# Expert units of 128 rows beside units of 256: one decoder layer on one core

## The chip, the core and the metric

The kernel runs on one core of a Trainium2 chip. Its engines run beside each other and meet through semaphores: TensorE (PE in the profile, its weight loads PEld), VectorE (DVE), ScalarE (ACT), GpSimd (POOL) and SyncE (SP). The metric is the device time of one execution in microseconds.

## The reference

Eight sequences of 256 rows of 512 numbers pass an attention block with its FFN, a WKV recurrence and a mixture of 16 experts with a shared expert. The change concerns the mixture:

```
scores = sigmoid(x @ gate_w.T)
_, topk_idx = top_k(scores + expert_bias, 4)
combine[t, e] = scores of the 4 chosen experts, divided by their sum, else 0
out = sum over e of combine[:, e] * ((silu(x @ wg[e].T) * (x @ wu[e].T)) @ wd[e].T)  + shared(x)
```

There are T = 2048 rows, 16 experts, four chosen per row, so 8192 (row, expert) pairs; wg and wu have 256 x 512, wd has 512 x 256 numbers.

## The kernel before

Everything is fp32, computed from two halves of each operand (a rounded one and the rest) in three products: each matrix product is three passes of matmuls (`PASSES`). ScalarE makes the rounded half, VectorE subtracts it for the rest.

**Routing.** VectorE turns the counts of each expert into places in a list. The list has RU = 47 units of UT = 256 rows (UR = 2 chunks of 128): enough for any routing, since each expert may leave one unit partly filled. `places()` holds these steps, `hots` builds one-hot rows that TensorE multiplies into the list, `lists()` converts it. Lists of units an expert does not need point at row numbers behind the output's 2048, and are computed all the same.

**Units.** A unit g belongs to one expert. GpSimd gathers its x rows (`fetch_x`, two DMAs of 128 rows of 2 KB) and the expert's weights (`fetch_w`, one DMA of 128 rows of 12 KB into one of RING = 4 buffers). Where the unit's expert is that of unit g - 4, which used the same buffer, all but 16 rows of the fetch are dropped. The order of units is such that each ring buffer walks through the sorted units. TensorE turns x (`turn`), multiplies W1 (gate and up) as the loaded side with x as the streaming side of 256 columns (`first_layer`, 48 matmuls), which gives the hidden values already turned; ScalarE applies silu, VectorE multiplies gate and up (`hidden`), both halve the product; TensorE multiplies it with W2 (`down`, 12 matmuls of 512 columns); ScalarE scales by the routing weight (`results`); GpSimd adds the rows to the output in memory by an indirect DMA that accumulates, two per unit.

**Order.** Every engine walks through slots g = 0 to 46. The slots overlap: slot g holds `turn(g+2)`, `first_layer(g+1)`, `down(g)` on TensorE; W2's half of g+1, x and W1 of g+2, the gate of g+1, the results of g on ScalarE; the same on VectorE, and fetches of g+4 and the stores of g on GpSimd. Each engine takes its instructions in order. Three waits matter: `set_y_at(g)` on VectorE and `results(g)` on ScalarE wait until the stores of unit g - 2 have landed, since their buffers are reused, and GpSimd's stores of g wait until those of g - 1 have landed, since two additions to the same output row must not overlap:

```
pool.wait_ge(y_stored[1 - g.par], 16 * UR * (g.turn + g.par)).then_inc(pool_passed, 1)
for h in range(UR):
    pool.wait_ge(y_made, UR * g.n + (h + 1)).then_inc(pool_passed, 1)
    pool.indirect_dma_start(out, bass.IndirectOffsetOnAxis(y_at[:, g.par, h:h + 1], 0),
                            y[:, g.par, h, :], None, compute_op=ALU.add)\
```

In the profile the tiles of this stage begin with `m_`: `m_w_raw` the fetched weights, `m_w_halves`, `m_xT_halves` and `m_hidden_halves` the halves, `m_g_ps` and `m_d_ps` the products of the two layers, `turns_ps` the turned x, `m_y_rows` the results. Weights are W1 (128x2048) and W2 (128x1024).

## Time and profile before

| | us |
|---|---|
| median of three runs | 1461.92 (1458.82 to 1463.59) |
| profiled execution | 1466.89 |
| its span, first to last instruction | 1465.1 |
| expert stage, first gather (996.7) to the end | 468.4 |
| TensorE busy over the span | 1339.7 (91%) |
| VectorE, ScalarE, GpSimd busy | 948.1, 645.0, 670.8 |
| mean granted TensorE clock | 0.954 |

The profiled execution's own time contains its span and 1.8 us around it. Busy shares are averages over stages with different limits: attention and FFN fill the time up to some 900 us, then the routing, in which VectorE is the busiest, and from 1006 us the 47 expert units. A granted clock of 1 is TensorE's full 2.4 GHz, 0.5 its lower level of 1.2 GHz.

### The profile page before, as it was taken

What the parts mean: (1) busy time and instruction counts of PE and PEld (TensorE: products, weight loads), DVE (VectorE), ACT (ScalarE), POOL (GpSimd) and SP (SyncE); (2) the same over time, 40 slices, a digit from 0 to 9 for tenths busy, and PEclk for the clock granted to TensorE, in tenths of its full rate; (3) what the DMA queues carried; (4) which work ended last, traced back from release to release, by engine and by line L of the source; (5) the groups of instructions that cost most, each with busy time, mean ns of one, the idle gap of its engine ahead of it and who ended that gap; (6) DMA issues with size and microseconds to landing.
All of it is one profiled execution on the core that took longest, in us unless ns stands there. A gap on an engine that the chain in (4) does not pass through costs nothing.

```text
span 1465.1 us, 22616 instructions
## 1 busy us (share of the span) xinstructions
PE 1339.7 (91%) x8176; PEld 1165.7 (80%) x8176; DVE 948.1 (65%) x1402; ACT 645.0 (44%) x994; POOL 670.8 (46%) x483
## 2 busy tenths in 40 slices
PE   6999999998559999999999977977999999999994
PEld 5888888887447877877778866866999999999994
DVE  6445444453244748889889999885666666666662
ACT  4222221222054535645554532113666666666662
POOL 2323342233243534444434411014888877777873
PEclk9999999999677999999999978898999999999997
DMA  6000000000032323333232300243677687877784
GB/s 233 16 15 14 14 0 14 14 0 0 0 105 76 126 101 109 107 110 121 86 130 101 101 29 28 88 158 117 153 139 170 135 242 174 200 170 171 146 229 67
DMA packets 50250, 146.97 MB, mean 100 GB/s; under 512 B 10034, under 2 KB 10290, under 8 KB 46900
## 3 DMA queue, kind: packets, MB, share of 16 engines
q0 software_dynamic: 27824, 81.95, 24.1%
q1 hardware_dynamic: 22372, 64.30, 12.7%
q8 instruction: 34, 0.56, 0.2%
q14 instruction: 20, 0.16, 0.0%
HBM read 154.46 MB, written 33.03 MB: 128 GB/s over the span
## 4 chain that ended last, share of the span: by engine, by line
PE 46%; DVE 16%; issue 4%; DMA 3%; POOL 2%; ACT 1%; POOLq 0%; DVEq 0%; ACTq 0%
PE m_g_ps L2217 15%; PE k_g_ps L1534 9%; PE k_d_ps L1546 8%; PE m_d_ps L2230 7%; DVE k_bb_sb L1226 3%; PE turns_ps L2203 2%; DMA out<-m_y_rows_sb,m_y_at_sb 2%; PE turns_ps L1556 1%; PE k_d_ps L1629 1%; POOL m_x_rows_sb L1873 1%; DVE k_ek_sb L1256 1%; DVE k_aa_sb L1234 1%; ACT k_ek_sb L1073 1%; DVE k_ev_sb L1356 1%; DVE k_hidden_halves_sb L1372 1%
## 5 line engine op out<-in xcount | busy, mean ns | idle before, releaser
L2217 PE MATMUL m_g_ps<-m_xT_halves_sb,m_w_halves_sb 128*128 128x256 f32 x2256 | 283.0, 285 | 0.0
L2217 PEld LDWEIGHTS m_g_ps<-m_xT_halves_sb,m_w_halves_sb 128*128 128x128 f32 x2256 | 274.5, 192 | 0.2 <-issue 0.2
L1900 POOL DMA_INDIRECT out<-m_y_rows_sb,m_y_at_sb x94 | 181.0, 1926 | 65.2 <-issue 35.1
L1534 PE MATMUL k_g_ps<-k_cols_halves_sb,k_w_halves_sb 128*128 128x512 f32 x768 | 190.1, 405 | 6.9 <-DVE k_hidden_halves_sb L1372 5.5
L1546 PE MATMUL k_d_ps<-k_w_halves_sb,k_hidden_halves_sb 128*128 128x512 f32 x768 | 189.1, 400 | 0.0
L1534 PEld LDWEIGHTS k_g_ps<-k_cols_halves_sb,k_w_halves_sb 128*128 128x128 f32 x768 | 149.3, 196 | 40.9 <-issue 7.5
L1546 PEld LDWEIGHTS k_d_ps<-k_w_halves_sb,k_hidden_halves_sb 128*128 128x128 f32 x768 | 144.8, 192 | 32.6 <-issue 3.5
L531 PE MATMUL proj_ps<-attn_w_halves_sb,hT_halves_sb 128*128 128x512 f32 x576 | 142.8, 402 | 2.7 <-DVE hT_halves_sb L372 2.5
L966 POOL TENSOR_TENSOR k_w_halves_sb<-k_w_raw_sb,k_w_halves_sb 128x1024 fp32r<-128x1024 f32 x34 | 82.2, 2417 | 136.5 <-ACT k_w_halves_sb L1027 136.5
L2230 PE MATMUL m_d_ps<-m_w_halves_sb,m_hidden_halves_sb 128*128 128x512 f32 x564 | 136.8, 392 | 0.0
L1873 POOL DMA_INDIRECT m_x_rows_sb<-xn_rows,m_x_at_sb x94 | 102.7, 1092 | 72.8 <-DVE m_x_at_sb L2027 42.7
L531 PEld LDWEIGHTS proj_ps<-attn_w_halves_sb,hT_halves_sb 128*128 128x128 f32 x576 | 107.6, 190 | 29.3 <-DVE attn_w_halves_sb L473 2.9
L2230 PEld LDWEIGHTS m_d_ps<-m_w_halves_sb,m_hidden_halves_sb 128*128 128x128 f32 x564 | 103.0, 188 | 19.5
L220 POOL TENSOR_TENSOR qk_rows_sb<-rot_cos_sb,rot_sin_sb 128x512 f32<-128x512 f32 x32 | 40.9, 1278 | 161.8 <-DVE rot_sin_sb L386 161.8
L1986 DVE TENSOR_TENSOR m_w_halves_sb<-m_w_raw_sb,m_w_halves_sb 128x2048 fp32r<-128x2048 f32 x47 | 107.6, 2289 | 2.6 <-ACT m_w_halves_sb L1923 2.3
L1991 DVE TENSOR_TENSOR m_w_halves_sb<-m_w_raw_sb,m_w_halves_sb 128x1024 fp32r<-128x1024 f32 x47 | 57.6, 1225 | 79.4 <-ACT m_w_halves_sb L1929 79.4
L971 POOL TENSOR_TENSOR k_w_halves_sb<-k_w_raw_sb,k_w_halves_sb 128x1024 fp32r<-128x1024 f32 x33 | 84.5, 2560 | 32.1 <-ACT k_w_halves_sb L1033 32.1
L1923 ACT ACTIVATE m_w_halves_sb<-m_w_raw_sb 128x2048 fp32r<-128x2048 f32 x47 | 90.4, 1923 | 11.3 <-DMA m_w_raw_sb<-moe_w,m_w_at_sb 11.3
L1883 POOL DMA_INDIRECT m_w_raw_sb<-moe_w,m_w_at_sb x47 | 65.9, 1402 | 59.2 <-issue 58.9
L1949 ACT ACTIVATE m_hidden_halves_sb<-m_hidden_sb 128x512 fp32r<-128x512 f32 x47 | 29.7, 632 | 141.1 <-DVE m_hidden_sb L2007 141.1
L225 POOL TENSOR_TENSOR norm_small_sb<-norm_small_sb,minus_half_sb 128x32 f32<-128x32 f32 x8 | 43.5, 5440 | 87.0 <-DVE norm_small_sb L419 87.0
L1039 ACT ACTIVATE k_g_ps<-k_g_ps,k_fc_b_sb 128x512 f32<-128x512 f32 x64 | 42.3, 661 | 63.7 <-PE k_g_ps L1534 63.2
(264 smaller groups left out, 2382.3 us busy)
## 6 DMA issues: line engine op xcount, KB each, us to landing
k_w_raw_sb<-ffn_w SPq DMA_DIRECT2D x64, 512.0 KB, 3.6
xin_sb<-x SPq DMA_DIRECT2D x8, 512.0 KB, 3.5
k_x_sb<-x SPq DMA_DIRECT2D x8, 512.0 KB, 4.2
k_vT_sb<-ctx SPq DMA_DIRECT2D x8, 512.0 KB, 3.5
xn_rows<-k_xn_rows_of_batch_sb SPq DMA_DIRECT2D x8, 512.0 KB, 3.0
out<-acc SPq DMA_DIRECT2D x16, 256.0 KB, 2.3
acc<-attn_w SPq DMA_DIRECT2D x3, 1024.0 KB, 13.8
k_w_raw_sb<-moe_w SPq DMA_DIRECT2D x3, 512.0 KB, 3.8
```

The source lines that it names most:

```text
L531: last = pe.matmul(bank, hT[:, i, st, k, :], whl[:, j, w, k, :], start=(n == 0 and k == 0), stop=(n == 2 and k == KC - 1))
L966: pool.tensor_tensor(w1h[:, par, 1, :], raw1[:, :], w1h[:, par, 0, :].bitcast(F32), ALU.subtract).then_inc(w1_lo, 1)
L971: pool.tensor_tensor(w2h[:, par, 1, :], raw2[:, :], w2h[:, par, 0, :].bitcast(F32), ALU.subtract).then_inc(w2_lo, 1)
L1534: last = pe.matmul(gps[:, c, :], w1(par, x, k, c), cols[:, y, k, bass.ds(j * TB, TB)], start=(m == 0 and k == 0), stop=(m == 2 and k == KC ...
L1546: last = pe.matmul(dps[:, t, :], hh[:, par, x, c, t * P:(t + 1) * P], w2(par, y, c), start=(e == 0 and m == 0 and c == 0), stop=(e == FS - ...
L1873: pool.indirect_dma_start(xr[:, g.par, h, :], None, xn, bass.IndirectOffsetOnAxis(x_at[:, g.par, h:h + 1], 0))\
L1883: pool.indirect_dma_start(raw[g.ring][:, :], None, w_rows_of, bass.IndirectOffsetOnAxis(w_at[:, g.ring, :], 0), bounds_check=(NE + 1) * P ...
L1900: pool.indirect_dma_start(out, bass.IndirectOffsetOnAxis(y_at[:, g.par, h:h + 1], 0), y[:, g.par, h, :], None, compute_op=ALU.add)\
L1923: act.activation(w1h[:, g.par, 0, :], raw[g.ring][:, 0:W1], ACT.Copy).then_inc(w1_hi, 1)
L1986: dve.tensor_tensor(w1h[:, g.par, 1, :], raw[g.ring][:, 0:W1], w1h[:, g.par, 0, :].bitcast(F32), ALU.subtract).then_inc(w1_lo, 1)
L2217: last = pe.matmul(gps[:, g.par, part, c, :], w1h[:, g.par, i, w:w + P], xh[:, g.par, j, k, :], start=(m == 0 and k == 0), stop=(m == 2 an ...
L2230: last = pe.matmul(dps[:, h, :], hh[:, g.par, i, c, h * P:(h + 1) * P], w2h[:, g.par, j, c * D:(c + 1) * D], start=(m == 0 and c == 0), st ...
```

## The change

The list is now made of chunks of 128 rows: LR = (8192 + 16 x 127) // 128 = 79 instead of 94. The 47 units are 32 pairs of 256 rows (`PAIRS`) and, after them, 15 singles of 128 rows (`SINGLES`). An expert's chunks go two by two into pairs; its odd one goes into a single, counted from the last single back. Pairs that do not fit into 32 fill singles from the first one on. In a single, the first layer has x (128 rows) as the loaded side and streams W1's 256 columns, so the hidden values come out in rows: after the product of gate and up, TensorE turns them (`turn_hidden`, two matmuls with the identity), ScalarE and VectorE halve them from PSUM (`turned_hidden_first`, `turned_hidden_rest`), and `down` has 6 matmuls. In a single, one gather and one scatter-add are issued instead of two. `TAIL` grows from 5 to 19, so units from 26 on are written out and not in the loop. `rows_ahead` and `stored` replace the counts with factor UR in all waits. `places()` gets steps for the odd chunks.

```diff
-RU = (B * S * TOPK + NE * (UT - 1)) // UT
-LR = RU * UR
+LR = (B * S * TOPK + NE * (P - 1)) // P
+SINGLES = NE - 1
+PAIRS = (LR - SINGLES) // UR
+RU = PAIRS + SINGLES
...
+                self.alone = self.known and self.n >= PAIRS
+                self.rows = 1 if self.alone else UR
...
             def slot(g):
                 if (g + 1).exists:
                     w2_first(g + 1)
+                if g.alone:
+                    turned_hidden_first(g)
                 if (g + 2).exists:
                     x_first(g + 2)
                     w1_first(g + 2)
                 if (g + 1).exists:
                     gated(g + 1)
-                    hidden_first(g + 1)
+                    if not (g + 1).alone:
+                        hidden_first(g + 1)
...
+                if g.alone:
+                    for part in range(2):
+                        for m, (i, j) in enumerate(PASSES):
+                            for k in range(KC):
+                                w = (part * KC + k) * I
+                                last = pe.matmul(gps[:, g.par, part, 0, :], xh[:, g.par, j, k, 0:P],
+                                                 w1h[:, g.par, i, w:w + I],
+                                                 start=(m == 0 and k == 0), stop=(m == 2 and k == KC - 1))
+                        last.then_inc(first_up, IC)
+                    return
...
+            def turn_hidden(g):
+                pe.wait_ge(hid_made, g.n + 1)
+                pe.wait_ge(hid_lo, g.n - 1)
+                for c in range(IC):
+                    last = pe.transpose(turned_hidden(g)[:, c, :], hid[:, 0, c * P:(c + 1) * P], ident[:, :])
+                last.then_inc(hid_turned, 1)
...
                 down(g)
+                if (g + 1).alone and (g + 1).exists:
+                    turn_hidden(g + 1)
...
+                step(lambda: dve.tensor_reduce(odd[:, :], over[:, :, :, 0], AX_X, ALU.add))
...
+                step(lambda: dve.tensor_scalar(odd_move[:, :], odd[:, :], float(-P), float(P * (LR - 1)),
+                                               ALU.mult, ALU.add))
...
+                step(lambda: dve.tensor_tensor(pick[:, 0, :, :], rank[:, :, :],
+                                               bcast(units[:, :].rearrange("p (e o) -> p e o", o=1),
+                                                     [P, NE, NT]), ALU.is_ge))
...
+                step(lambda: dve.tensor_tensor(rank[:, :, :], rank[:, :, :], pick[:, 0, :, :], ALU.add))
```

TensorE at the end of the program, before: the turn of x for the last unit, its first layer, then the second layers of the last two units.

```order
L2203 MATMUL turns_ps<-identity,m_x_rows_sb 128x128 x8
L2217 MATMUL m_g_ps<-m_xT_halves_sb,m_w_halves_sb 128x256 x48
L2230 MATMUL m_d_ps<-m_w_halves_sb,m_hidden_halves_sb 128x512 x12
L2217 MATMUL m_g_ps<-m_xT_halves_sb,m_w_halves_sb 128x256 x48
L2230 MATMUL m_d_ps<-m_w_halves_sb,m_hidden_halves_sb 128x512 x24
```

After:

```order
L2275 MATMUL turns_ps<-identity,m_x_rows_sb 128x128 x4
L2289 MATMUL m_g_ps<-m_w_halves_sb,m_xT_halves_sb 128x256 x24
L2319 MATMUL m_d_ps<-m_w_halves_sb,m_hidden_halves_sb 128x512 x6
L2308 MATMUL m_g_ps<-identity,m_hidden_sb 128x128 x2
L2289 MATMUL m_g_ps<-m_w_halves_sb,m_xT_halves_sb 128x256 x24
L2319 MATMUL m_d_ps<-m_w_halves_sb,m_hidden_halves_sb 128x512 x6
L2308 MATMUL m_g_ps<-identity,m_hidden_sb 128x128 x2
L2319 MATMUL m_d_ps<-m_w_halves_sb,m_hidden_halves_sb 128x512 x6
```

A single has 24 and 6 matmuls, and behind each second layer stands the turn of the next unit's hidden values, which waits for VectorE's product.

ScalarE in one slot near the end, before: W2's rounded half, x, W1's, the gate, the hidden values, the results.

```order
L1929 ACTIVATE m_w_halves_sb<-m_w_raw_sb 128x1024
L1936 ACTIVATE m_xT_halves_sb<-turns_ps 128x4x128 x2
L1923 ACTIVATE m_w_halves_sb<-m_w_raw_sb 128x2048
L1943 ACTIVATE m_gate_sb<-m_g_ps 128x512
L1949 ACTIVATE m_hidden_halves_sb<-m_hidden_sb 128x512
L1957 ACTIVATE m_y_rows_sb<-m_d_ps,m_list_sb 128x512 x2
```

After, the same slot in a single:

```order
L1954 ACTIVATE m_w_halves_sb<-m_w_raw_sb 128x1024
L1982 ACTIVATE m_hidden_halves_sb<-m_g_ps 128x2x128
L1961 ACTIVATE m_xT_halves_sb<-turns_ps 128x4x128
L1948 ACTIVATE m_w_halves_sb<-m_w_raw_sb 128x2048
L1969 ACTIVATE m_gate_sb<-m_g_ps 128x256
L1990 ACTIVATE m_y_rows_sb<-m_d_ps,m_list_sb 128x512
```

The halving of the hidden values has moved from behind the gate to ahead of x and W1, into the next slot, and reads TensorE's turned copy.

VectorE in one slot near the end, before: W2's rest, the store's addresses, x, the next gather's addresses, W1's rest, the weights' address, the product, its rest.

```order
L1991 TENSOR_TENSOR m_w_halves_sb<-m_w_raw_sb,m_w_halves_sb 128x1024
L2034 TENSOR_SCALAR m_y_at_sb<-m_list_sb 128x2
L1998 TENSOR_TENSOR m_xT_halves_sb<-turns_ps,m_xT_halves_sb 128x4x128 x2
L2027 TENSOR_SCALAR m_x_at_sb<-m_list_sb 128x2
L1986 TENSOR_TENSOR m_w_halves_sb<-m_w_raw_sb,m_w_halves_sb 128x2048
L2019 TENSOR_SCALAR m_w_at_sb<-m_weight_rows_sb 128x1
L2007 TENSOR_TENSOR m_hidden_sb<-m_gate_sb,m_g_ps 128x512
L2012 TENSOR_TENSOR m_hidden_halves_sb<-m_hidden_sb,m_hidden_halves_sb 128x512
```

After:

```order
L2027 TENSOR_TENSOR m_w_halves_sb<-m_w_raw_sb,m_w_halves_sb 128x1024
L2057 TENSOR_TENSOR m_hidden_halves_sb<-m_g_ps,m_hidden_halves_sb 128x2x128
L2079 TENSOR_SCALAR m_y_at_sb<-m_list_sb 128x1
L2034 TENSOR_TENSOR m_xT_halves_sb<-turns_ps,m_xT_halves_sb 128x4x128
L2072 TENSOR_SCALAR m_x_at_sb<-m_list_sb 128x1
L2022 TENSOR_TENSOR m_w_halves_sb<-m_w_raw_sb,m_w_halves_sb 128x2048
L2064 TENSOR_SCALAR m_w_at_sb<-m_weight_rows_sb 128x1
L2044 TENSOR_TENSOR m_hidden_sb<-m_gate_sb,m_g_ps 128x256
```

The rest of the hidden values stands behind W2's rest, ahead of the addresses, x and W1; the product is the slot's last.

## Rows read from the trace of the kernel before

**Rows 1.** Window, its length, busy PE, PEld, DVE, ACT, POOL, clock, DMA share, GB/s.

```profile
1060.00:1160.00 100.00, 100.00 (x734) 94.47 (x732) 67.93 (x98) 67.38 (x88) 82.35 (x55) 1.00 0.72 149
```

**Rows 2.** Chain of waits, expert stage: start us, length us, engine, tile, line.

```profile
1089.27 5.75 PE m_g_ps L2217 x48
1095.02 2.76 PE m_d_ps L2230 x12
1098.65 5.75 PE m_g_ps L2217 x48
```

**Rows 3.** Instructions by line and shape, 1060 to 1435: busy us, mean ns of one.

```profile
L1986 DVE TENSOR_TENSOR m_w_halves_sb<-m_w_raw_sb,m_w_halves_sb 128x2048 fp32r<-128x2048 f32 x40 | 91.5, 2289 | 1.9 <-ACT m_w_halves_sb L1923 1.5
...
L1923 ACT ACTIVATE m_w_halves_sb<-m_w_raw_sb 128x2048 fp32r<-128x2048 f32 x40 | 77.0, 1924 | 1.7 <-DMA m_w_raw_sb<-moe_w,m_w_at_sb 1.7
...
L1998 DVE TENSOR_TENSOR m_xT_halves_sb<-turns_ps,m_xT_halves_sb 128x512 fp32r<-128x512 f32 x80 | 51.5, 685 | 0.0
L1991 DVE TENSOR_TENSOR m_w_halves_sb<-m_w_raw_sb,m_w_halves_sb 128x1024 fp32r<-128x1024 f32 x40 | 49.0, 1226 | 69.4 <-ACT m_w_halves_sb L1929 69.4
L1936 ACT ACTIVATE m_xT_halves_sb<-turns_ps 128x512 fp32r<-128x512 f32 x80 | 43.2, 598 | 0.0
L1929 ACT ACTIVATE m_w_halves_sb<-m_w_raw_sb 128x1024 fp32r<-128x1024 f32 x40 | 42.1, 1053 | 0.0
...
L2007 DVE TENSOR_TENSOR m_hidden_sb<-m_gate_sb,m_g_ps 128x512 f32<-128x512 f32 x40 | 27.1, 677 | 0.0
...
L1943 ACT ACTIVATE m_gate_sb<-m_g_ps 128x512 f32<-128x512 f32 x40 | 24.2, 604 | 0.0
```

**Rows 4.** Timeline of GpSimd: start us, length us, instruction, wait before it.

```profile
1177.04 1.62 POOL L1900 DMA_INDIRECT out<-m_y_rows_sb,m_y_at_sb  x1 [0.31 <-issue]
...
1207.41 1.62 POOL L1900 DMA_INDIRECT out<-m_y_rows_sb,m_y_at_sb  x1 [2.45 <-issue]
...
1216.11 1.62 POOL L1900 DMA_INDIRECT out<-m_y_rows_sb,m_y_at_sb  x1 [0.31 <-issue]
...
1220.51 1.19 POOL L1873 DMA_INDIRECT m_x_rows_sb<-xn_rows,m_x_at_sb  x1 [0.31 <-issue]
...
1224.64 1.62 POOL L1900 DMA_INDIRECT out<-m_y_rows_sb,m_y_at_sb  x1 [0.31 <-issue]
```

**Rows 5.** Chain of waits near the end, same columns as rows 2.

```profile
1423.56 8.04 DMA out<-m_y_rows_sb,m_y_at_sb
...
1450.19 4.83 DMA out<-m_y_rows_sb,m_y_at_sb
```

**Rows 6.** Timeline of GpSimd: stores of unit 31 and unit 46, columns as rows 4.

```profile
1319.53 1.62 POOL L1900 DMA_INDIRECT out<-m_y_rows_sb,m_y_at_sb  x1 [0.31 <-issue]
...
1455.90 1.56 POOL L1900 DMA_INDIRECT out<-m_y_rows_sb,m_y_at_sb  x1 [4.15 <-DMA out<-m_y_rows_sb,m_y_at_sb]
1457.77 1.56 POOL L1900 DMA_INDIRECT out<-m_y_rows_sb,m_y_at_sb  x1 [0.30 <-issue]
```

**Rows 7.** Waits, 1020 to 1465: who, for whom, us in total, times, longest.

```profile
DVE m_y_at_sb L2034 <- DMA out<-m_y_rows_sb,m_y_at_sb: 31.2, 22, 4.0
```

**Rows 8.** Timeline of VectorE in the routing, columns as rows 4.

```profile
931.66 0.18 DVE L2110 TENSOR_SCALAR m_first_place_sb<-m_first_place_sb 128x16 f32<-128x16 f32 x1
931.87 0.42 DVE L2111 TENSOR_TENSOR m_rank_sb<-m_rank_sb,m_first_place_sb 128x256 f32<-128x256 f32 x1
...
978.00 0.94 DVE L2057 TENSOR_TENSOR m_row_hot_sb<-m_row_hot_sb,k_routing_consts_sb 128x752 f32<-128x752 f32 x1
```

**Rows 9.** Windows ahead of and in the routing, columns as rows 1.

```profile
880.00:890.00 10.00, 8.69 (x49) 7.74 (x50) 10.00 (x16) 2.48 (x3) 0.00 (x0) 0.83 0.01 2
...
980.00:990.00 10.00, 8.00 (x47) 7.42 (x48) 9.93 (x11) 0.00 (x0) 0.00 (x0) 1.00 0.01 2
```

**Rows 10.** The page's parts on DMA queues, then issues (last number: us to landing).

```profile
q0 software_dynamic: 27824, 81.95, 24.1%
...
out<-m_y_rows_sb,m_y_at_sb POOLq DMA_INDIRECT x94, 5.5
```

More of the change, by code:

```diff
@@ L1760, in moe_phase @@
         edges = np.cumsum([0] + ROUTING)
-        before, same, starts, unit_no, expert_row, columns, row_starts, unused, token_no, beyond = (
+        before, same, starts, unit_no, single_no, expert_row, columns, row_starts, unused, token_no, beyond = (
             done.consts[:, edges[n]:edges[n + 1]] for n in range(len(ROUTING)))
@@ L1839, in first, with stored @@
                 return self.known and self.c < n
-        HEAD, TAIL = 2, 5
+        HEAD, TAIL = 2, SINGLES + RING
+        def stored(turns):
+            return turns * UR if not isinstance(turns, int) else turns + min(turns, PAIRS // 2)
         def slots(eng, slot, start=0, end=UN - TAIL):
@@ L2156, in slot @@
                     w2_rest(g + 1)
+                if g.alone:
+                    turned_hidden_rest(g)
                 set_y_at(g)
@@ L2166, in slot @@
                     hidden(g + 1)
-                    hidden_rest(g + 1)
+                    if not (g + 1).alone:
+                        hidden_rest(g + 1)
             dve.wait_ge(done.xn_stored, 16 * B)
@@ L2301, in routing_constants @@
     token = 1 + column + P * np.arange(NT, dtype=np.float32)[None, :]
-    order = np.arange(RU) // RING + np.arange(RU) % RING * ((RU + RING - 1) // RING)
-    assert sorted(order) == list(range(RU))
-    starts = (UT * order[:, None] + P * np.arange(UR)[None, :]).reshape(-1)
+    pair, single = np.arange(PAIRS), np.arange(SINGLES)
+    order = pair // RING + pair % RING * (PAIRS // RING)
+    assert sorted(order) == list(pair)
+    row_no = np.concatenate([(UR * order[:, None] + np.arange(UR)[None, :]).reshape(-1), UR * PAIRS + single])
+    unit_no = np.concatenate([order, PAIRS + single // UR])
     beyond = np.where(column < KEPT, 0, (NE + 1) * P).astype(np.float32)
-    return {"routing": np.concatenate([before, rows(same), rows(UT * np.arange(B)), rows(order), row,
-                                       rows(np.arange(P)), rows(starts), unused, token, beyond], 1)}
+    return {"routing": np.concatenate([before, rows(same), rows(P * np.arange(CH)), rows(unit_no),
+                                       rows(SINGLES - 1 - single), row,
+                                       rows(np.arange(P)), rows(P * row_no), unused, token, beyond], 1)}
 def kernel(**inputs):
```

125 lines of the change are left out of this document (85 added, 40 removed).

## The prediction

> **What bounds the kernel now.** I read the stages first, then the chain of waits, then the durations, then GpSimd's order. Only the expert stage changes, from 1006 us on, and the routing ahead of it. In that stage TensorE has no idle time while VectorE and GpSimd have some [rows 1]. The chain of waits there is TensorE alone: 48 first-layer matmuls in 5.75 us, 12 second-layer matmuls in 2.76 us and 0.87 us of turning x, 9.38 us a unit, 47 times, padding included [rows 2]. From 1361 us the chain leaves TensorE: each unit's scatter-add may start only when that of the unit before has landed, and GpSimd's stores trail behind the matmuls. So two loops matter. TensorE's is at 9.38 us; GpSimd's is 8.53 us a unit when little weight is fetched, and 10.12 us (three slots from 1177.04 to 1207.41) when whole experts are fetched in a row [rows 4]. TensorE never waited for it: VectorE took the waits, up to 4.0 us at a time, in its slack [rows 7].
>
> **TensorE's work of a single.** 24 first-layer matmuls of the same 256 columns (2.88 us at 0.12), six second-layer ones (1.38), four turns of x (0.44), two of the hidden values (0.22): 4.9 us against 9.38 [rows 2]. Fifteen times this would be 67 us, and I do not expect it, because two other loops are longer than 4.9.
>
> **The compute loop of a single.** Before, hidden values were halved inside a slot; now TensorE turns them, and this turn stands behind the second layer of the unit before and ahead of all of the next slot's work. ScalarE waits for it ahead of the halving of the next-but-one x and W1, so W1 queues behind it; VectorE's product, which the next turn needs, stands behind W1's rest. The loop from one product to the next: turn with its own latency 0.4; ScalarE halves the turned 256 columns 0.39 (604 ns less 256 columns at 0.85, the slope between its 1053 and 1924 ns); x 0.54; W1 1.92; VectorE's W1 rest 2.29; product 0.41 (677 ns less 256 columns at 1.04, VectorE's slope) [rows 3]. That is 5.95, and with some five handoffs of 0.05, 6.2 us. The turned copy has no row: it is bounded by 0.1 and by the whole 0.60 of 512 columns, so the loop lies between 5.9 and 6.5. VectorE's own work is 1.23 + 0.41 + 0.69 + 2.29 + 0.41, 5.0 us, and hides inside.
>
> **The store loop of a single.** A scatter-add landed 4.83 us after its issue with nothing else in the queue, 5.5 in the median; the next was issued 0.88 later (1450.19 + 4.83 to 1455.90) [rows 5, 6, 10]. So a single takes 5.7 to 6.4 us here, about the same as the compute loop. GpSimd's own instructions do not bind: the pair slot of 8.53 loses one store (1.62) and one gather (about 1.0) with their gaps. I take 6.2 us a light single. The Trainium skill, DMA: Bandwidth & Descriptors, Anatomy of one DMA, prices such a transfer at about 2.0 us plus its bytes at 436 GB/s, 2.6 us for these 256 KB. By that estimate the store loop would be 3.5 us and would drop out; the time would be that of the compute loop, the same 6.2. Here the landings of 4.8 and 5.5 us decide.
>
> **Which weights are fetched whole.** The routing of these inputs needs 73 chunks of 128, as 34 pairs and 5 odd ones. Before, 17 of 47 units fetch a whole expert (128 rows of 12 KB) and 30 only 16 rows; with two gathers or scatters of 256 KB per unit that gives 81.9 MB, and the queue shows 81.95 [rows 10]. After, by the same arithmetic on the new tables, 23 are whole: units 0 to 3, 9 to 11, 13 to 16, 19, 22, 25, 26, 31 to 34, and 43 to 46; the queue should carry 82.3 MB, so bytes stay equal while their places do not. A fetch is issued four slots ahead, so 43 to 46 are fetched in the single slots 39 to 42. There the store queues behind the weights: it landed 8.04 us after issue [rows 5]. In pairs a whole fetch added 10.12 − 8.53 = 1.6 us to a slot, so I take 6.2 + 1.6 = 7.8 us for these four; bounds are 6.2 (hidden) and 8.04 + 0.88 = 8.9.
>
> **Pairs.** The 32 pair slots stay at 9.38. Before, three whole fetches in a row added 3 × (10.12 − 9.38) = 2.2 us of lag and cost TensorE nothing. Now seven of eight fetches in a row are whole, slots 5 to 12, and four more in slots 27 to 30: about 5 and 3 us of lag, of which the slack eats the most. I take 2.5 us of TensorE stall, between 0 and 8 (all of it).
>
> **Routing.** VectorE is busy nearly throughout there and on the chain. The change adds some eight steps of 16 columns at 0.21, three of 256 at 0.45, two longer ones of 240 at 0.4, and widens three: 4.8 us. The eight rounds of one-hot rows shrink from 94 to 79 columns a chunk row, 752 to 632: 120 columns × 1.04 ns × three operations × eight = 3.0 us less, and the list steps some 0.4 [rows 8]. Net +1.4 us; if the matmuls cover the added steps it is −3, at worst +5.
>
> **The sum.** GpSimd's stores carry the end, so I count by them. Before, unit 31's store starts at 1319.53 and unit 46's at 1455.90, 136.4 us [rows 6]. After, those fifteen steps are: one from a pair's two stores into the first single, 1.92 + 5.3 + 0.88 = 8.1; seven light ones, 43.4; four behind whole fetches, 31.2; three at the end with nothing fetched, 4.9 + 0.9 each, 17.5. Together 100.2, 36.2 less. The last unit's second store, 1.9 us after its first (1457.77), falls away. Stalls of pairs +2.5, routing +1.4. Change: −36.2 − 1.9 + 2.5 + 1.4 = −34 us. Against the profiled execution, span 1465.1 and time 1466.9, this gives 1431 and 1433; that execution lies 5 us above the median of the three runs, 1461.9, so in their terms **1428 us**.
>
> **Rivals.**
> (a) *TensorE alone bounds the singles*, because the loops overlap better than I read them. For it: all engines' own work is near 5 us. Against it: the landing of 4.83 has no way round. Singles at 5.2: fifteen us less, 1413.
> (b) *The whole fetches hurt pairs more.* For it: VectorE already waited 4.0 us. Eleven slots each 1.2 us over 9.38 cost 13, of which 2.5 is counted: about 1440.
> (c) *Every single's store lands as late as one behind weights*, since HBM traffic per microsecond is higher. For it: 8.04. Against it: no light single has a whole fetch in its slot. 11 × (8.9 − 6.2) = 30 us: 1458, within 0.3% of before.
> (d) *Slower: TensorE's clock falls to its lower level, 1.2 of 2.4 GHz, in the singles*, as it now waits in each slot. A single's 4.9 us become 9.8, and with the turn's wait of 1.2 about 11 us, longer than a pair. Fifteen of them are 165 us against 100: 1493. The sign turns once the fifteen singles average 6.7 + 34/15 = 8.9 us. For it: from 880 to 890 the granted clock was 0.83 with TensorE 87% busy. Against it: from 980 to 990 it was 1.00, the full 2.4 GHz, with TensorE 80% busy and 1.0 us gaps between bursts [rows 9]; a single gives 4.9 of 6.2 us, 79%, with one gap of 1.3. The Trainium skill, TensorE: Matmul & The Clock Gate, Why this matters for your kernels, speaks against this change: matmuls with few rows should be padded, or the clock swings between its levels. The row of 80% busy at full clock contradicts it for gaps of this length; the four slots behind whole fetches have longer ones. If only those run low, some 12 us are lost, 1440.
>
> **How the numbers follow.** The forecast, around 1428 with its own range 1418 to 1437, has 0.75. (a) has 0.06, (b) and the partial form of (d) together 0.12, (c) 0.03, the full (d) 0.04. Faster by over 0.3% are the first three, 0.93; within 0.3%, which is about what a measurement of this kernel can tell from no change, is most of (c), 0.03; slower 0.04. The range leaves out (c), (d) and most of (a): 1415 to 1444.
>
> **What would show it.** After: TensorE gapless at 9.38 us a pair up to about 1315 us, save for a few us near units 9 to 18; then single slots of 6.2 us with one gap each, ahead of the two turns of hidden values; VectorE waiting for the halved W1; store starts 6.2 us apart, 7 to 9 in slots 39 to 42, landings near 5 and 8; the software queue at 82.3 MB; granted clock 1.00 in the light singles. It is wrong if the granted clock there is well under 1, if light stores land at 7 us and more, or if TensorE stands still in the pairs for over 8 us together.

## The result, and the profile after

| us | before | after |
|---|---|---|
| median | 1463.6 (11 runs, 1458.8 to 1470.9) | 1453.7 (11 runs, 1446.5 to 1458.9) |
| profiled execution | 1466.9 | 1449.4 |
| its span | 1465.1 | 1447.4 |

The ratio is 0.993, with a 95% interval from 0.9905 to 0.9951: faster by 9.9 us in the medians, where 34 were forecast. The time lies above the forecast's whole range. The two profiled executions differ by more, 17.7 us: that of before was 3.3 us above its median, that of after 4.3 below.

**The stages.** Windows of the kernel after, columns as in [rows 1]:

```profile
1060.00:1160.00 100.00, 97.87 (x709) 91.77 (x708) 63.12 (x91) 61.89 (x83) 74.45 (x51) 1.00 0.86 222
1160.00:1260.00 100.00, 100.00 (x725) 94.19 (x724) 67.86 (x98) 64.42 (x85) 76.88 (x55) 1.00 0.81 190
1260.00:1315.00 55.00, 53.18 (x379) 49.45 (x378) 36.20 (x53) 37.68 (x49) 41.35 (x27) 1.00 0.87 211
1315.00:1380.00 65.00, 49.69 (x288) 44.89 (x288) 37.24 (x63) 35.88 (x47) 47.03 (x27) 0.84 0.53 104
1380.00:1420.00 40.00, 28.04 (x179) 25.48 (x180) 24.59 (x38) 23.68 (x30) 26.16 (x14) 0.91 0.78 221
```

The pairs go as forecast: TensorE is gapless but for 4 us, at full clock, though DMA moves 222 GB/s where [rows 1] has 149. In the singles, from 1315 us, no engine is busy for 80% of the time and the granted clock is 0.84 to 0.91, well under the 1.00 that I forecast.

**Where the stores stand.** GpSimd's timeline after, the first store of unit 31 and that of unit 46, for [rows 6]:

```profile
1322.80 3.60 POOL L1925 DMA_INDIRECT out<-m_y_rows_sb,m_y_at_sb  x1 [2.06 <-ACT m_y_rows_sb L1990]
...
1437.82 1.55 POOL L1925 DMA_INDIRECT out<-m_y_rows_sb,m_y_at_sb  x1 [3.75 <-DMA out<-m_y_rows_sb,m_y_at_sb]
```

Fifteen steps take 115.0 us; 136.4 before, 100.2 forecast. Here is the miss. The first row already shows something else that [rows 4] and [rows 6] did not have: the issue of a store, 1.62 us there, takes 3.60.

**One single slot.** The chain of waits after, columns as in [rows 2]:

```profile
1379.70 6.80 DMA out<-m_y_rows_sb,m_y_at_sb
1386.52 0.07 DVE m_y_at_sb L2079
1386.60 0.68 DVE m_xT_halves_sb L2034
...
1387.34 2.20 DVE m_w_halves_sb L2022
...
1389.98 0.44 PE m_g_ps L2308 x2
1390.42 0.44 PE turns_ps L2275 x4
1390.86 4.38 PE m_g_ps L2289 x24
```

And the timeline of VectorE and then of GpSimd around the first of these rows, columns as in [rows 4]:

```profile
1378.80 0.15 DVE L2079 TENSOR_SCALAR m_y_at_sb<-m_list_sb 128x1 int32<-128x1 f32 x1 [2.01 <-DMA out<-m_y_rows_sb,m_y_at_sb]
1378.87 0.68 DVE L2034 TENSOR_TENSOR m_xT_halves_sb<-turns_ps,m_xT_halves_sb 128x512 fp32r<-128x512 f32 x1
...
1379.53 2.28 DVE L2022 TENSOR_TENSOR m_w_halves_sb<-m_w_raw_sb,m_w_halves_sb 128x2048 fp32r<-128x2048 f32 x1
```

```profile
1379.70 3.59 POOL L1925 DMA_INDIRECT out<-m_y_rows_sb,m_y_at_sb  x1 [1.07 <-DVE m_x_at_sb L2072]
...
1387.42 3.60 POOL L1925 DMA_INDIRECT out<-m_y_rows_sb,m_y_at_sb  x1 [1.53 <-DVE m_x_at_sb L2072]
```

When a store lands, both engines are released: GpSimd for the next store, 0.90 us later, and VectorE for the addresses, behind which stand x's rest and then W1's rest, 0.73 us later. So W1's rest starts 0.17 to 0.24 us ahead of the store, in every slot from unit 32's to unit 43's. The store's issue ends at 1383.29, which is 1.48 after the end of W1's rest (1381.81), and its transfer lands 6.80 us after its start in place of 4.83 [rows 5]. 6.8 + 0.9 is the period of 7.7 us; the seven light periods are 7.6 to 8.3, 7.8 on average.

TensorE's clock does not set this period. Of the 14 first layers of singles from 1315 us on, seven span 3.1 us, as at full clock, and seven 4.6 to 5.2. The slot of the store at 1379.70 has a first layer of the first kind, and its period is 7.72 all the same:

```profile
1382.89 3.12 PE L2289 MATMUL m_g_ps<-m_w_halves_sb,m_xT_halves_sb 128*128 128x256 f32 x24
```

The same fixed distance holds outside the singles. Two stores of a pair in the kernel after, GpSimd's timeline:

```profile
1065.28 1.62 POOL L1925 DMA_INDIRECT out<-m_y_rows_sb,m_y_at_sb  x1 [0.31 <-issue]
1067.21 2.18 POOL L1925 DMA_INDIRECT out<-m_y_rows_sb,m_y_at_sb  x1 [0.30 <-issue]
```

The first starts inside x's rest (1064.08 to 1065.36), whose other operand is in PSUM; it takes 1.62. The second starts inside W1's rest (1065.64 to 1067.93) and ends 1.46 after it. From 1060 to 1310 us, 27 of 52 store issues start inside an operation with two SBUF operands and end 1.44 to 1.49 us after it, 2.24 us long in the median; the other 25 take 1.62. In the singles it is 3.6 us until unit 43. In the kernel before the same two kinds stand from 1060 to 1420 us, 38 held (2.17 us in the median) and 38 free (1.62). I had the 1.62 from [rows 4, 6] and never looked at the others. The Trainium skill, GPSIMD Engine Reference, 1. Specifications, names this: GpSimd's SBUF interfaces are shared with VectorE, with contention when VectorE has two SBUF inputs or uses a two-port performance mode. The rows agree for two SBUF inputs, and add the size.

**The rest of the profile.** Instructions by line and shape, 1335 to 1420, for [rows 3]:

```profile
L1925 POOL DMA_INDIRECT out<-m_y_rows_sb,m_y_at_sb x12 | 43.0, 3582 | 21.8 <-DVE m_x_at_sb L2072 14.0 <-DVE m_y_at_sb L2079 4.4 <-ACT m_y_rows_sb L1990 1.8
...
L2022 DVE TENSOR_TENSOR m_w_halves_sb<-m_w_raw_sb,m_w_halves_sb 128x2048 fp32r<-128x2048 f32 x11 | 25.1, 2281 | 0.0
L1948 ACT ACTIVATE m_w_halves_sb<-m_w_raw_sb 128x2048 fp32r<-128x2048 f32 x11 | 21.0, 1909 | 4.5 <-DMA m_w_raw_sb<-moe_w,m_w_at_sb 4.5
...
L2044 DVE TENSOR_TENSOR m_hidden_sb<-m_gate_sb,m_g_ps 128x256 f32<-128x256 f32 x11 | 4.5, 410 | 0.0
L1982 ACT ACTIVATE m_hidden_halves_sb<-m_g_ps 128x256 fp32r<-128x256 f32 x11 | 4.2, 381 | 11.7 <-PE m_g_ps L2308 11.7
```

The estimated 0.41 and 0.39 us for 256 columns measured 0.410 and 0.381. Waits from 1310 to 1447, columns as in [rows 7], whose 31.2 us over the whole stage compare with 47.0 here in the singles alone; then the DMA queue, for [rows 10]:

```profile
DVE m_y_at_sb L2079 <- DMA out<-m_y_rows_sb,m_y_at_sb: 47.0, 16, 5.3
...
PE m_g_ps L2308 <- DVE m_hidden_sb L2044: 30.6, 14, 3.5
```

```profile
q0 software_dynamic: 24464, 82.34, 23.1%
```

The forecast of 82.3 MB was met.

### The profile page after: what moved, and what is told of

Same layout as the page of the kernel before. It is cut to its first block, busy times and chain, and to the rows that moved or that the text cites. A ratio compares the mean times of both kernels' runs of the same rounds, so it can differ in the third digit from the quotient of the medians.

```text
span 1447.4 us, 21183 instructions
## 1 busy us (share of the span) xinstructions
PE 1284.7 (89%) x7696; PEld 1110.1 (77%) x7696; DVE 929.1 (64%) x1403; ACT 622.9 (43%) x964; POOL 643.3 (44%) x453
## 3 DMA queue, kind: packets, MB, share of 16 engines
q0 software_dynamic: 24464, 82.34, 23.1%
## 4 chain that ended last, share of the span: by engine, by line
PE 37%; DVE 17%; DMA 10%; issue 5%; POOL 2%; ACT 1%; POOLq 0%; DVEq 0%
DMA out<-m_y_rows_sb,m_y_at_sb 9%; PE k_g_ps L1537 9%; PE k_d_ps L1549 8%; PE m_g_ps L2299 8%; PE m_d_ps L2319 3%; DVE k_bb_sb L1229 3%; PE k_d_ps L1632 2%; PE turns_ps L2275 1%; PE turns_ps L1559 1%; DVE m_w_halves_sb L2022 1%; PE m_g_ps L2289 1%; PE k_g_ps L1617 1%; DVE k_ek_sb L1259 1%; POOL m_x_rows_sb L1898 1%; DVE k_aa_sb L1237 1%
## 5 line engine op out<-in xcount | busy, mean ns | idle before, releaser
L1925 POOL DMA_INDIRECT out<-m_y_rows_sb,m_y_at_sb x79 | 177.8, 2250 | 77.3 <-issue 33.9
L2299 PE MATMUL m_g_ps<-m_xT_halves_sb,m_w_halves_sb 128*128 128x256 f32 x1536 | 192.6, 285 | 2.1 <-DVE m_w_halves_sb L2022 1.3
L2299 PEld LDWEIGHTS m_g_ps<-m_xT_halves_sb,m_w_halves_sb 128*128 128x128 f32 x1536 | 186.8, 192 | 2.6 <-issue 2.6
L2319 PE MATMUL m_d_ps<-m_w_halves_sb,m_hidden_halves_sb 128*128 128x512 f32 x474 | 116.6, 392 | 0.9 <-DVE m_hidden_halves_sb L2057 0.9
L1898 POOL DMA_INDIRECT m_x_rows_sb<-xn_rows,m_x_at_sb x79 | 86.4, 1093 | 63.1 <-DVE m_x_at_sb L2072 40.2
L2319 PEld LDWEIGHTS m_d_ps<-m_w_halves_sb,m_hidden_halves_sb 128*128 128x128 f32 x474 | 86.0, 189 | 17.0 <-DVE m_hidden_halves_sb L2057 1.2
L1908 POOL DMA_INDIRECT m_w_raw_sb<-moe_w,m_w_at_sb x47 | 57.7, 1227 | 66.8 <-issue 66.1
L1990 ACT ACTIVATE m_y_rows_sb<-m_d_ps,m_list_sb 128x512 f32<-128x512 f32 x79 | 52.0, 681 | 37.2 <-PE m_d_ps L2319 32.2
```

Of the source, the lines that this page charges most:

```text
L1898: pool.indirect_dma_start(xr[:, g.par, h, :], None, xn, bass.IndirectOffsetOnAxis(x_at[:, g.par, h:h + 1], 0))\
L1908: pool.indirect_dma_start(raw[g.ring][:, :], None, w_rows_of, bass.IndirectOffsetOnAxis(w_at[:, g.ring, :], 0), bounds_check=(NE + 1) * P ...
L2299: last = pe.matmul(gps[:, g.par, part, c, :], w1h[:, g.par, i, w:w + P], xh[:, g.par, j, k, :], start=(m == 0 and k == 0), stop=(m == 2 an ...
L2319: last = pe.matmul(dps[:, h, :], hh[:, g.par, i, c, h * P:(h + 1) * P], w2h[:, g.par, j, c * D:(c + 1) * D], start=(m == 0 and c == 0), st ...
```

## The experiments

Theory P: the hold of store issues by VectorE's two-operand operations makes the singles 7.7 us. Rivals: T, TensorE's lower clock and the turn of the hidden values; M, memory traffic, which makes stores land late; B, the two result buffers. All kernels are edits of the kernel after, but for one, and all ratios are to the kernel before. "Periods" are the distances of store starts from unit 31's first to unit 46's. Light periods are those from unit 32 to 39.

**Addresses late.** The store's addresses are set behind W1's rest, so VectorE's W1 rest no longer waits for the landing.

```diff
-                set_y_at(g)
+                else:
+                    set_y_at(g)
...
                     w1_rest(g + 2)
+                if g.alone:
+                    set_y_at(g)
```

> Edit: in the singles VectorE writes the store's addresses (which wait for the landing of the stores of unit g - 2) behind W1's rest and no longer ahead of x's rest. Theory P (port): in the changed kernel the landing of a store lets both engines go at once; W1's rest starts 0.17 us ahead of the next store's issue, and an issue that starts inside it ends 1.45 us after its end, so it takes 3.6 us and not 1.6, and the landing 6.8 us and not 4.9. With this edit the issue cannot start inside W1's rest: issue 1.6 us, landing near 5, singles 6.2 to 6.6 us instead of 7.8, the execution some 18 us below the changed kernel, ratio to before near 0.980. Rival T (turn and clock): the compute loop with TensorE's lower clock takes 7.8 us; nothing moves, ratio 0.993 or, as the product now waits for the landing, above. Rival M (memory): a store lands 6.8 us after its start whatever VectorE does; singles stay at 7.7.

Ratio 0.985 (0.9803 to 0.989), median 1441.1. Light periods 5.8 to 7.2, issues 1.6 to 3.5, no longer the same in each slot; fifteen steps in 104.4 us. The computing of each single is the same; only the meeting is gone, in part: the stores of units 33 to 43 still fall into W1's rest, most of them later in it.

**W1's rest in two.** In the singles, two operations of 1024 columns in place of one of 2048.

```diff
+                if g.alone:
+                    half = W1 // 2
+                    dve.tensor_tensor(w1h[:, g.par, 1, 0:half], raw[g.ring][:, 0:half],
+                                      w1h[:, g.par, 0, 0:half].bitcast(F32), ALU.subtract)
+                    dve.tensor_tensor(w1h[:, g.par, 1, half:W1], raw[g.ring][:, half:W1],
...
```

> Edit: in the singles W1's rest is two VectorE instructions of 1024 columns instead of one of 2048. Theory P: a store's issue gets in after the first, so it is held up to 1.1 us instead of 2.1: issue 2.6 us, landing 5.8, singles 6.7 us, some 13 us below the changed kernel, ratio near 0.984. Rivals T and M: VectorE has one instruction more and nothing less to do; singles 7.8 us or a little more, ratio 0.993.

Ratio 0.983 (0.9788 to 0.9873), median 1439.7. Issues of 1.61 us in the light slots but for the first (2.54), periods 5.6 to 6.5, fifteen steps in 100.9 us. VectorE has more work, not less, and 14 us are gone. The edit touches neither the turn nor the memory traffic (82.34 MB as before), so it speaks against T and M as what makes 7.7. It helped more than expected (1.61 us for 2.6), because with the shorter hold a store lands before VectorE comes to the addresses; VectorE then no longer starts with the landing, and in the light slots behind the first the stores start outside W1's rest.

**Four result buffers.** The singles' results and addresses use both halves of the buffers, so neither ScalarE nor VectorE waits for the landing of the store before last.

```diff
-                    dve.wait_ge(y_stored[g.par], 16 * stored(g.turn))
+                    dve.wait_ge(y_stored[g.par], 16 * stored(g.y_free))
-                dve.tensor_scalar(y_at[:, g.par, 0:g.rows],
+                dve.tensor_scalar(y_at[:, g.par, g.y_half:g.y_half + g.rows],
```

> Edit: the singles use both halves of each result buffer and of the address buffer in turn, so VectorE and ScalarE wait for the landing of the stores of unit g - 4 and not g - 2. Theory P: VectorE no longer starts with a landing, so W1's rest and the issue fall apart or together by chance; the chain of stores (landing plus 0.9) stays: between 5.9 and 7.7 us a single, I take 6.8, ratio 0.984. Rival B (two buffers are the bound, not the port): 6.2 us a single, ratio 0.977, with issues of either length. Rival T: 7.8, ratio 0.993.

Ratio 0.988 (0.9839 to 0.9926), median 1446.2; periods from 7.8 falling to 6.2 and rising to 8.5, issues 2.0 to 3.6, 106.2 us. B has a part in the lock-step, as what brings the two engines together; the four buffers alone did not bring the 6.2 us that B forecast.

**Weights loaded.** The singles compute the first layer as the pairs do: W1 is the loaded side, x streams with 128 columns, no turn of hidden values.

```diff
-                                last = pe.matmul(gps[:, g.par, part, 0, :], xh[:, g.par, j, k, 0:P],
-                                                 w1h[:, g.par, i, w:w + I],
+                                    last = pe.matmul(gps[:, g.par, part, c, 0:P], w1h[:, g.par, i, w:w + P],
+                                                     xh[:, g.par, j, k, 0:P],
...
-                if (g + 1).alone and (g + 1).exists:
-                    turn_hidden(g + 1)
```

> Edit: the singles keep their 128 rows, but as in the pairs W1 is the loaded side and x the streaming one (48 matmuls of 128 columns instead of 24 of 256), so the hidden values need no turn; ScalarE and VectorE halve them in the slot in which they arise. Theory P: the store chain is the bound, so singles stay near 7.8 us whichever side is loaded, ratio 0.993. Rival T: the loop through the turn is the bound; without it singles fall by 1 us or more, ratio 0.98 or below.

Ratio 0.993 (0.9905 to 0.996), median 1455.9, as the kernel after, though the fifteen steps of the profiled execution took 121.6 us (115.0 after). Window of this kernel, two of its stores, and two first layers from its chain of waits:

```profile
1345.00:1375.00 30.00, 28.70 (x229) 26.85 (x228) 19.28 (x33) 18.00 (x24) 23.08 (x13) 1.00 0.47 95
```

```profile
1359.51 3.60 POOL L1925 DMA_INDIRECT out<-m_y_rows_sb,m_y_at_sb  x1 [1.27 <-DVE m_x_at_sb L2071]
...
1367.15 3.60 POOL L1925 DMA_INDIRECT out<-m_y_rows_sb,m_y_at_sb  x1 [1.03 <-DVE m_x_at_sb L2071]
```

```profile
1353.84 5.55 PE m_g_ps L2286 x48
...
1361.72 5.55 PE m_g_ps L2286 x48
```

The clock is granted in full, the turn is gone, and the light periods are 7.6 to 7.9 all the same. But this run does not decide against T. The 48 matmuls take 5.55 us, and with the second layer (1.44) and the turn of x (0.44) TensorE works 7.4 us a slot; the chain of waits from 1345 to 1384 us is TensorE alone. So this kernel's singles could not have fallen by the 1 us that T forecast. What speaks against T are the slots of the kernel after at full clock, and the two pieces above.

**Small pieces.** Singles with W1's rest in four operations and W2's in two, all of 512 columns.

```diff
+                pieces, size = (4, W1 // 4) if g.alone else (1, W1)
+                for n in range(pieces):
+                    part = slice(n * size, (n + 1) * size)
```

> Kernel after, but in the 15 singles W1's rest is taken in four operations of 512 columns and W2's rest in two of 512, so that no two-operand operation is longer than about 0.6 us. Theory P (a store issue of GpSimd waits for the end of the VectorE operation with two SBUF operands in which it starts, then needs 1.45 us): no issue in the singles over 0.6 + 1.45 = 2.1 us, against up to 3.6 after and 3.5 with W1's rest in two; light periods 5.7 to 6.3, store 31 to store 46 about 98 us (100.9 with W1's rest in two), ratio about 0.981. Theory M (stores land late because of memory traffic or the scatter itself): cutting finer changes nothing over two pieces or, by more fixed cost on VectorE (about 4 x 0.06 us a single), costs 2 us.

Ratio 0.982 (0.9786 to 0.985), median 1437.2. No issue in the singles over 2.01 us, light periods 5.8 to 6.6, fifteen steps in 99.7 us. Finer than two pieces gives 1.2 us in these steps; in the whole time a gain is not shown, since the intervals overlap.

**One operand.** W1's rest in the singles reads the raw weights alone; the low part of W1 is left out of the product.

```diff
+                    dve.tensor_scalar(w1h[:, g.par, 1, :], raw[g.ring][:, 0:W1], 0.0, None, ALU.mult)\
```

> Kernel after, but in the 15 singles W1's rest is one operation with one SBUF operand (the raw weights times zero) over the same 2048 columns; this leaves the low part of W1 out of the product. Theory P: an issue that starts inside it is not held, as little as one that starts inside x's rest, whose second operand is in PSUM (1.62 us in each such case of the kernel after); stores in the light singles take 1.6 us if they start there, periods near 6.0 us, store 31 to 46 about 98 us, ratio about 0.98. Rival L: any long VectorE operation that reads and writes SBUF holds the issue, so that it ends 1.45 us after this one too, and the gain is only what the operation itself is shorter (if it takes 2.2 us as before, nothing: ratio 0.993; if it takes 1.1 us, 1 us a single, ratio 0.983 and issues of about 2.5 us).

Ratio 0.986 (0.9826 to 0.989), median 1441.8; light periods 6.6 to 6.9. VectorE's row, then GpSimd's:

```profile
1382.55 1.22 DVE L2023 TENSOR_SCALAR m_w_halves_sb<-m_w_raw_sb 128x2048 fp32r<-128x2048 f32 x1
```

```profile
1382.72 2.53 POOL L1925 DMA_INDIRECT out<-m_y_rows_sb,m_y_at_sb  x1 [1.80 <-DVE m_x_at_sb L2076]
```

My reading of P, that one operand is enough to let the issue through, is wrong. The operation is twice as fast, 1.22 us, and still holds the issue: the issue ends at 1385.25, 1.48 us after it. That is what the other half of the page's sentence, on the two-port mode, would give, and rival L of the expectation in its second form. A long one-operand operation at the single rate was not run. Of length alone the run says this: an operation 1.06 us shorter makes the issue 1.06 shorter (3.59 to 2.53) and the period 0.9 to 1.0 shorter.

**Two pieces, no whole fetch.** Singles with W1's rest in two, and with weights left over from earlier units, so that none of them is fetched whole and the output is another.

```diff
+                step(lambda: dve.memset(kept[:, PAIRS - RING:RU - RING], 1.0))
```

> Kernel with W1's rest in two pieces, but the singles fetch no whole expert (the table says kept for each of them, so their weights are left over from earlier units and the values are not those of the reference). 8 of 23 whole fetches fall away: those of units 32 to 34, issued in pair slots 28 to 30, and of 43 to 46, issued in single slots 39 to 42, and 31 MB less 24 stay. Prediction's term: a whole fetch adds 1.6 us to each of four single slots; periods there were 8.4, 7.0, 9.4 and 6.6 with two pieces and would be 6.2: some 7 us less, ratio about 0.978. If the whole fetches cost nothing there and the port does it, the periods stay near 7 to 9 us: ratio 0.983 as with two pieces.

Ratio 0.980 (0.9766 to 0.9834), median 1433.8. The four slots behind the fetches average 6.5 us where they averaged 7.9 with them, a difference of 1.4 each; but three other slots were longer (7.6, 7.5, 7.5), and the fifteen steps took 101.0 us, as with the fetches. The ratio lies between the two forecasts, 0.978 and 0.983, and its interval holds both. M explains 1.4 us in four slots, not the 7.7 in all. The chain of waits of this kernel has no landing between 1376 and 1410:

```profile
1376.02 4.36 PE m_g_ps L2297 x24
1380.38 1.41 PE m_d_ps L2327 x6
...
1383.40 0.37 ACT m_hidden_halves_sb L1982
1383.78 0.49 ACT m_xT_halves_sb L1961
1384.26 1.81 ACT m_w_halves_sb L1948
...
1387.24 1.22 DVE m_w_halves_sb L2026
...
1388.53 0.34 DVE m_hidden_sb L2051
...
1388.91 0.44 PE m_g_ps L2316 x2
1389.35 0.44 PE turns_ps L2283 x4
1389.78 4.36 PE m_g_ps L2297 x24
```

This is the compute loop of the prediction, with one difference: it goes through both layers of TensorE and takes two slots, 13.76 us from one first layer to the next but one, 6.9 a slot. The clock has a part in it: every other first layer ran lowered here, 4.36 us, with a granted clock of 0.89 from 1345 to 1375. With W1's rest in two and the fetches left in, the same loop stood in the chain at full clock (1.00), 12.42 us or 6.2 a slot:

```profile
1351.75 2.87 PE m_g_ps L2296 x24
...
1364.17 2.87 PE m_g_ps L2296 x24
```

So once the stores are free, a lowered clock costs about 0.7 us a slot, by these two traces. The seven light slots of this run took 47.3 us against 43.1 with the fetches, which is near seven times 0.7, and it ate what the other slots had gained.

**Two pieces and four buffers.** Both of those edits together.

> W1's rest in two pieces and four result buffers for the singles, so that the addresses and results of a single need not wait for the landing of the store before last. Theory P with lock-step (both engines are released by the same landing, and then meet): each of the two took away a part; together store 31 to 46 near 97 us, ratio about 0.979. Theory: only one chain is left (landing 4.9 + 0.9 = 5.8 us a single), which the four buffers do not touch, since a store still waits for the landing of the one before: nothing over two pieces alone, ratio 0.983.

Ratio 0.983 (0.9795 to 0.9862), median 1438.5, fifteen steps in 103.4 us. Nothing over two pieces alone, as the second theory said.

**Two pieces and fill.** TensorE turns the identity 14 times into an unused bank in each single.

```diff
+                if g.alone and g.n >= PAIRS + 2 and (g + 1).exists:
+                    for n in range(14):
+                        pe.transpose(dps[:, 1, 0:P], ident[:, :], ident[:, :])
```

> W1's rest in two pieces in the singles, and TensorE fills its gap there: behind each single's second layer 14 extra turns of the identity into an unused PSUM bank (1.5 us), ahead of the turn of the hidden values, in 14 singles. It adds 21 us of work to TensorE that nothing waits for. Theory T (with the stores free, the loop product, turn, first layer, product is what sets 6.2 us, and the lower clock in the gaps costs it 1 us of 4.1 against 3.1): the granted clock goes to 1.00 in the singles, first layers take 3.1 us, light periods near 5.8, store 31 to 46 about 96 us against 100.9, ratio about 0.979. Theory P alone (the stores' chain of landings, 4.9 + 0.9, and the compute loop through ScalarE and VectorE set it): the clock rises and nothing else changes, ratio 0.983; if the fill stands in the turn's way, 3 to 5 us slower, 0.986.

Ratio 0.985 (0.9821 to 0.9885), median 1443.2. Windows from 1345 to 1375 with two pieces alone and, under it, with the fill:

```profile
1345.00:1375.00 30.00, 24.78 (x174) 21.78 (x173) 24.65 (x43) 22.00 (x30) 20.09 (x15) 1.00 0.60 119
```

```profile
1345.00:1375.00 30.00, 29.76 (x227) 27.35 (x226) 22.96 (x41) 21.09 (x28) 22.93 (x14) 1.00 0.55 105
```

The forecast of T, 0.979, lies outside the interval. But the run had little clock to give back: with two pieces alone it was already 1.00 from 1345 to 1405 us, and only behind that lower (0.95 from 1375 to 1410, 1.00 with the fill). The fill took up nearly all of TensorE's idle time, 29.76 of 30 us. The Trainium skill, TensorE: Matmul & The Clock Gate, Why this matters for your kernels, has matmuls with few rows looped with all tiles of the contracted dimension in a row, or padded, or else the clock swings between its levels. The kernel after agrees on the clock, with 0.84 to 0.91 in the singles; with two pieces the light singles ran unpadded at 1.00. The light slots had also fallen into another rhythm of this code: issues of 2.53 us, ending 1.5 behind the first of the two pieces, VectorE waiting for each landing again, and periods of 6.4 to 6.8. What the full clock gives with the stores free is to be read from the two chains above and not from this run.

**Two pieces in all units, in the kernel before, and small pieces in all units.** The first two have this edit, on the kernel after and on that of before:

```diff
-                dve.tensor_tensor(w1h[:, g.par, 1, :], raw[g.ring][:, 0:W1], w1h[:, g.par, 0, :].bitcast(F32),
-                                  ALU.subtract).then_inc(w1_lo, 1)
+                half = W1 // 2
+                dve.tensor_tensor(w1h[:, g.par, 1, 0:half], raw[g.ring][:, 0:half],
+                                  w1h[:, g.par, 0, 0:half].bitcast(F32), ALU.subtract)
...
```

The third takes the small pieces in pairs too:

```diff
-                pieces, size = (4, W1 // 4) if g.alone else (1, W1)
+                pieces, size = (4, W1 // 4)
```

> W1's rest in two pieces in pairs and singles alike. In the pairs of the kernel after, 27 of 52 store issues up to 1310 us start inside a two-operand operation and last 2.24 us in place of 1.62. If this hold is a part of what GpSimd's lag costs TensorE in the pairs (it stood still for 2.1 us from 1060 to 1160 and 1.8 from 1260 to 1315), 2 to 4 us less than with two pieces in the singles alone, ratio 0.980 to 0.982. If TensorE hides it in the pairs, which I take: the same, 0.983, or 1 us worse by VectorE's extra operation.

> The kernel before, with W1's rest in two pieces in all 47 units. Theory P: the hold costs only where a store issue stands on the path that sets the end. Before, TensorE sets 9.38 us a unit and GpSimd's slot of 8.53 hides inside, so the same edit is worth nothing here: ratio 0.998 to 1.002. Rival G (two pieces are better wherever they stand, since VectorE and GpSimd hold each other up all the time): some 0.6 us in each of 47 units off the loop, in the stretches that GpSimd sets at least: ratio 0.99 or less, and the gain over the kernel after is no property of the singles.

> Pieces of 512 columns for W1's and W2's rests in pairs and singles: in the pairs VectorE has six operations for two, about 4 x 0.07 us more of a slot of 9.38 that it fills to two thirds. Issues in pairs never over 2.1 us. If the hold costs TensorE anything in the pairs, this takes the most of it: 3 to 4 us under the pieces in singles alone (0.982), 0.979. If not: 0.982 or up to 0.984 by VectorE's added work ahead of a product that TensorE waits for.

| | ratio (95%) | median us | light issue (before: first store of the pair) | light periods | unit 31 to 46 |
|---|---|---|---|---|---|
| two in all units | 0.984 (0.9808, 0.9879) | 1439.0 | 2.53 | 6.5 to 6.8 | 104.6 |
| before, two in all | 0.999 (0.9972, 1.0015) | 1461.3 | 1.62 | 8.8 to 10.2 | 138.9 |
| small pieces in all | 0.978 (0.9747, 0.9812) | 1433.4 | 1.61 | 6.0 to 6.4 | 99.3 |

In the kernel before the edit is worth nothing, and rival G fell. The edit did not take the hold away there, though. From 1060 to 1420 us 49 of 76 stores were held, 2.40 us in the median, against 38 at 2.17 without it; one of them:

```profile
1090.20 2.43 POOL L1900 DMA_INDIRECT out<-m_y_rows_sb,m_y_at_sb  x1 [0.31 <-issue]
```

So more hold cost nothing where TensorE sets the units; what less hold would give the kernel before was not run. Small pieces in all units is the best version of this study, 1433 against 1454 for the kernel after; its interval overlaps that of small pieces in singles alone, so a gain in the pairs is likely but not shown. Unit 0's store to unit 31's took 292.2 us against 295.0 to 297.4 in the kernel after and the eight others with its pairs and fetches, and TensorE stood still for none of the 255 us from 1060 to 1315, against 4.0 after. Two of its stores, GpSimd's timeline, for the 7.7 us apart above:

```profile
1348.62 1.61 POOL L1925 DMA_INDIRECT out<-m_y_rows_sb,m_y_at_sb  x1 [0.46 <-issue]
...
1354.81 1.62 POOL L1925 DMA_INDIRECT out<-m_y_rows_sb,m_y_at_sb  x1 [0.31 <-issue]
```

## Why the prediction was wrong, step by step

The fifteen steps by the forecast's own terms, in us:

| term | forecast | after | small pieces in all |
|---|---|---|---|
| into the first single | 8.1 | 10.0 | 8.1 |
| seven light ones | 43.4 | 54.7 | 43.3 |
| four behind whole fetches | 31.2 | 32.0 | 30.4 |
| three at the end | 17.5 | 18.4 | 17.5 |
| sum | 100.2 | 115.0 | 99.3 |

**The step that failed** is "the store loop of a single", where the prediction took a store as issued in its free time and landed "4.83 us after its issue", 5.7 to 6.4 us for the loop. It measured 6.8 and 7.7: the issue was held behind W1's rest. The fifteen steps are 14.8 of the 16.4 us by which the span (1447.4) missed its forecast (1431), the seven light ones 11.3 of them. With the hold out of the light slots but the first (where it is left, issues take 2.0 us in place of 3.6), the same sum is met within 1 us, and each of its four terms within 0.8. What was wrong was not a loop left out but a duration read from rows in which the issue was free, though half of the stores in the trace of before were held; and the change let VectorE's longest operation and the store be released by one landing. The prediction's own list of signs had it: "light stores land at 7 us and more".

**Whole fetches.** The forecast said 1.6 us for each of four slots. In the kernel after they cost 0.2 (8.0 on average against 7.8), because the held landing covered them; with small pieces 1.4 (7.6 against 6.2). Right size, hidden in the kernel after.

**The compute loop** of 6.2 us could be seen only once the stores were free. With small pieces in all units it is the chain of waits from 1340 to 1371 us, the turns, W1, W1's rest and the product, in the order of the forecast:

```profile
1346.04 0.44 PE m_g_ps L2317 x2
...
1347.51 1.91 ACT m_w_halves_sb L1948
...
1350.05 1.89 DVE m_w_halves_sb L2025 x3
...
1352.00 0.34 DVE m_hidden_sb L2053
...
1352.38 0.44 PE m_g_ps L2317 x2
```

It takes 6.34 us a slot, inside the forecast's bounds of 5.9 to 6.5, and the light periods were 6.0 to 6.4. With W1's rest in two the chain went through TensorE's two layers instead, which the forecast had left beside the loop, at 6.2 a slot with the full clock and 6.9 with a lowered one.

**Pairs.** Unit 0's store to unit 31's: 295.0 us before, 297.4 after, +2.4 where +2.5 was forecast. That it came so close is in part luck, since eight other kernels with the same pairs and fetches took 295.0 to 297.1. Rival (b) fell; its 1.2 us a slot over 9.38 was not what [rows 4] give either, 10.12 − 9.38 = 0.74.

**Routing** was mis-sized. From the first of its scans to the first gather's addresses it took 84.2 us (912.94 to 997.14) and 80.75 before (914.99 to 995.74): +3.5 against +1.4, inside the bound of +5. The steps ahead of the one-hot rows grew by 6.0 in place of 4.8, the rounds with the wait behind them shrank by 2.5 in place of 3.0, and the list steps by 0.1 in place of 0.4. In the two profiled executions the first gather's addresses come 1.4 us later, the forecast's number, but by luck: that of after came to the routing 2.05 us earlier.

**The end.** The forecast took 1.9 us off for unit 46's second store. The span ends 9.6 us after the first store's start, 9.2 before, and 9.4 to 9.7 in the other kernels with one store. The last store lands 4.8 us after its start, at 1442.6, and no engine or DMA has work from 1443 on; before, the last store lands between 1462.7 and 1463.0. So the saving came up to the landing, and was lost in the time from there to the end of the span, 4.8 us in place of 2.1 to 2.4. Why that grew stays open.

**Rivals.** (a) fell, as no engine's own work set the singles. (c) forecast one price for every single, 8.9 us by memory traffic; 7.8 came, by another cause, since cutting W1's rest left the traffic as it was and took the light slots to 6.2. (d) was half there: the clock did fall, to 0.84, where I forecast 1.00, but the slots at full clock were no shorter, so it cost nothing here. It followed from the failed step, and did not cause it: once the stores were free and the slots 6.2 us long, the clock was 1.00 from 1345 to 1405 us with two pieces and with small pieces in the singles. The argument from [rows 9] held for the gaps it was made for, and did not reach to those of up to 3.5 us that came.

**Left open.** The medians differ by 9.9 us and the profiled executions by 17.7; the profile doesn't tell where single executions differ. Of the two rhythms of the same two-piece code (1.61 us issues and 6.2 us, or 2.53 and 6.7) the traces show what differs, VectorE finding the landing done or waiting for it, but not which comes when.

## What to carry to other kernels

Where GpSimd's indirect DMAs stand on the path that sets the end, read the spread of their issue times, not the shortest: a group of issues at 1.62 and another at 2.2 is a second state with a cause, and a change of schedule can put all of them into the worse one. Then look at what the same event releases on VectorE, and keep long operations with two SBUF operands away from that moment, or cut them into pieces. Here the cuts cost nothing where VectorE had slack, and where TensorE set the pace even more hold left the time as it was. And before a run is to decide against a rival, add up each engine's own work in it: two kernels here had filled TensorE by 96 and 99%, and could not show what their rival forecast. A sum of terms is best tested by an edit that removes the suspected term alone and by comparing the sum again.
